# Perceiver block on one core: the row of maxima moved by DMA, one ring of queries, and a second buffer for the DMA-summed denominators

**Trace summary.** One profiled execution on the slowest core, in us unless ns is written; L12 is line 12 of the kernel. 1 busy time (PEld: TensorE's weight loads), 2 busy tenths in 40 slices (PEclk: granted clock), 3 DMA queues, 4 the chain that ended last, 5 costly groups with the idle time before them and its releaser, 6 DMA issues. The chain is left out here.

```text
span 1479.6 us, 20134 instructions
## 1 busy us (share of the span) xinstructions
PE 1413.4 (96%) x7580; PEld 918.9 (62%) x7580; DVE 861.6 (58%) x1356; ACT 711.7 (48%) x1292; POOL 785.1 (53%) x253
## 2 busy tenths in 40 slices
PE   7999999999899999999999999999999995979899
PEld 6678888888664555555555555555555432767677
DVE  5343433433486777787777778777877403455442
ACT  4222222222275666666666667666766673331211
POOL 5000000000087898889889888988988853222332
PEclk9999999999999999999999999999999997989999
DMA  8377576575456765776686677667766534210020
GB/s 274 110 240 226 172 220 197 181 238 179 163 139 162 183 169 154 171 183 174 161 183 169 168 172 185 175 155 172 180 169 156 115 86 147 85 58 1 29 86 29
DMA packets 102069, 230.03 MB, mean 155 GB/s; under 512 B 9889, under 2 KB 42913, under 8 KB 88546
## 3 DMA queue, kind: packets, MB, share of 16 engines
q1 hardware_dynamic: 92914, 162.86, 37.3%
q0 software_dynamic: 9072, 66.06, 20.1%
HBM read 102.14 MB, written 53.61 MB: 105 GB/s over the span
## 5 line engine op out<-in xcount | busy, mean ns | idle before, releaser
L740 DVE TENSOR_REDUCE parts<-pass 128x1 f32<-128x512 f32 x952 | 580.5, 681 | 182.1 <-PE pass L649 180.6
L779 POOL TENSOR_TENSOR pool_sum<-prob,pool_sum 128x2048 f32<-128x2048 f32 x124 | 577.3, 4656 | 30.4 <-ACT prob L811 21.2
L811 ACT ACTIVATE prob<-score 128x512 f32<-128x512 f32 x993 | 502.6, 626 | 122.7 <-PE score L670 122.0
L670 PE MATMUL score<-q,keys 97*128 97x512 f32 x993 | 406.2, 412 | 2.9 <-PEq L86 2.5
L649 PE MATMUL pass<-keys,q 96*128 96x512 f32 x952 | 379.6, 399 | 0.0
L776 POOL TENSOR_TENSOR pool_sum<-prob 128x2048 f32<-128x2048 f32 x16 | 73.0, 4562 | 463.3 <-ACT prob L811 463.3
L670 PEld LDWEIGHTS score<-q,keys 97*128 97x128 f32 x993 | 187.7, 189 | 153.3 <-issue 82.4
L683 PE MATMUL out_ps<-prob,vh 128*32 128x512 f32 x2048 | 244.4, 601 | 3.7 <-ACT prob L811 3.7
L649 PEld LDWEIGHTS pass<-keys,q 96*128 96x128 f32 x952 | 181.9, 191 | 28.7 <-issue 2.7
L251 ACT ACTIVATE khi<-proj,bk_sb 128x512 fp32r<-128x512 f32 x64 | 44.1, 690 | 217.7 <-PE proj L401 217.7
L683 PEld LDWEIGHTS out_ps<-prob,vh 128*32 128x32 f32 x2048 | 55.3, 109 | 125.3 <-issue 95.2
(11 more groups left out here) (202 smaller groups left out, 1366.8 us busy)
## 6 DMA issues: line engine op xcount, KB each, us to landing
dma_sum<-prob POOLq DMA_DIRECT2D x63, 1024.0 KB, 8.1
keys<-keys_high SPq DMA_DIRECT2D x112, 256.0 KB, 4.7
keys_high<-khi SPq DMA_DIRECT2D x16, 1024.0 KB, 4.4
keys_low<-klo SPq DMA_DIRECT2D x16, 1024.0 KB, 7.8
values<-o_part SPq DMA_DIRECT2D x16, 1024.0 KB, 8.8
vh<-values SPq DMA_DIRECT2D x32, 512.0 KB, 7.6
o_part<-in_ctxT SPq DMA_DIRECT2D x15, 1024.0 KB, 10.9
keys<-keys_low SPq DMA_DIRECT2D x56, 256.0 KB, 4.2
```

What stands on the lines that cost most here:

```text
L670: pe.matmul(score_bank(h, k)[:, :], keys[0:KM, u, k * P:(k + 1) * P], q2[0:KM, u, :], start=True, stop=True).then_inc(score_ready, 1)
L740: dve.tensor_reduce(parts[:, n % C, n // C:n // C + 1], pass1[n % UNIT_BANKS][:, :], AX.X, ALU.max).then_inc(part_done, 1)
L779: pool.tensor_tensor(total, four(q), total, ALU.add).then_inc(pool_added, 1)
L811: act.activation(prob[:, k % SLOTS, :], score_bank(h, k)[:, :], ACT.Exp, scale=1.0 / math.sqrt(HD)).then_inc(exp_done, 1)
```

**Timings so far.**

- time, median of 3 (lowest, highest): 1480.64 us (1479.3, 1482.27)
- profiled execution: time, span: 1481.34 us, 1479.6 us
- granted TensorE clock, mean: 0.982
- busy: PE, DVE, ACT, POOL: 96%, 58%, 48%, 53% of the span
- GpSimd's add of one B quad: 4.66 us mean, 9 in a head
- scores of 500 to 1100 us: 746, which is 64 in 51.5 us
- DMA queues, share of 16 engines: 37.3% (hardware), 20.1% (software, the D quads)

**Reference program.**

```python
q = query @ Wq + bq; k = key @ Wk + bk; v = value @ Wv + bv    # 512 x 512 and 8192 x 512
scores = einsum('bhqd,bhkd->bhqk', q, k) / sqrt(32)
attn = softmax(scores, axis=-1)
out = einsum('bhqk,bhkd->bhqd', attn, v) @ Wo + bo
```

**Modification.**

- The row of maxima of heads 1 to 15: VectorE writes the negated maxima to a tile `low` (128 x 4), and SyncE moves them into row 96 of the queries by four DMAs of 128 values of 4 bytes each. TensorE's four turning products and ScalarE's copy remain for head 0 alone.
- One ring `qs` of three heads of queries, read by units and scores alike, takes the place of `q1` and `q2` of two heads each; a head's queries are loaded once.
- Owners of a head's quads: 10 B, 4 D and 2 P quads become 10 B, 5 D and 1 P quad. The D quads are summed in two buffers in turn, and the first D quad of a head is quad 0 where it was quad 4. Of the last head 6 B, 3 D and 7 P become 5 B, 4 D and 7 P.
- The denominators use the bank of the unit issued two steps earlier.
- The constant `spread` is built at the start of `finish`, not in `project_context`.

```diff
-DEN_AT, TURN_AT = 12, 58
+DEN_AT = 12
-OWNER = "BBBBDBBDBBDBBDPP"
-LAST_OWNER = "BBBBDBBDPPDPPPPP"
+OWNER = "DBBDBBDBBDBBDBBP"
+LAST_OWNER = "DBBDBBDBPDPPPPPP"
...
 def dma_adds(h, q=QUADS - 1):
-    return 16 * (len(quads_of(OWNER, "D")) * h + sum(k <= q for k in quads_of(owners(h), "D")))
+    return 16 * (len(quads_of(OWNER, "D")) * (h // 2) + sum(k <= q for k in quads_of(owners(h), "D")))
...
-        dma_sum = sb("dma_sum", [P, 4 * S])
+        dma_sum = sb("dma_sum", [P, 2, 4 * S])
+        low = sb("low", [P, C], F32R)
...
-            return pass1[UNIT_BANKS - 1] if h >= H - 2 else pass1[(DEN_AT + AHEAD) % UNIT_BANKS]
+            return pass1[UNIT_BANKS - 1] if h >= H - 2 else pass1[DEN_UNIT % UNIT_BANKS]
+        DEN_UNIT = DEN_AT + AHEAD - 2
...
+            def move_row(h):
+                sp.wait_ge(part_done, PARTS * (h + 1))
+                for t in range(C):
+                    sp.dma_start(qs[KS:KM, h % 3, t * P:(t + 1) * P].bitcast(F32), low[:, t:t + 1].bitcast(F32)).then_inc(row_in, 16)
...
                 if h < H - 2:
                     sp.wait_ge(p1_ready, UNITS * (h + 1))
-                    load_q(q1, q1_in, h + 2, u)
+                    if h:
+                        sp.wait_ge(score_ready, KT * h)
+                    load_q(h + 2)
                 for c in range(LOADS):
+                    if h < H - 1 and c == LOADS - 1:
+                        move_row(h + 1)
...
-                if h < H - 2:
-                    load_q(q2, q2_in, h + 2, u)
...
-                if n == TURN_UNIT + UNIT_BANKS:
-                    pe.wait_ge(turn_copied, h)
-                if h > 1 and n == DEN_AT + AHEAD + UNIT_BANKS:
+                if h > 1 and n == DEN_UNIT + UNIT_BANKS:
                     pe.wait_ge(den_evac, h - 1)
...
-            def turn(h):
-                pe.wait_ge(part_done, PARTS * (h + 1) + (TURN_UNIT + 1 if h < H - 1 else 0))
-                for t in range(C):
-                    m = pe.matmul(turn_bank[0:1, t * P:(t + 1) * P], mx[:, t:t + 1], ident[:, :], start=True, stop=True)
-                m.then_inc(turned, 1)
...
                 if k == 0:
-                    if i:
-                        pe.wait_ge(q2_in[u], 48 * i)
-                    pe.wait_ge(turn_copied, h + 1)
+                    if h:
+                        pe.wait_ge(row_in, 16 * C * h)
+                    else:
+                        pe.wait_ge(turn_copied, 1)
...
             def denominators(h):
                 bank = den_bank(h)
-                pe.wait_ge(dma_added, dma_adds(h))
+                pe.wait_ge(dma_added[h % 2], dma_adds(h))
                 if h < H - 2:
-                    pe.wait_ge(part_done, PARTS * (h + 2) + DEN_AT + AHEAD + 1)
+                    pe.wait_ge(part_done, PARTS * (h + 2) + DEN_UNIT + 1)
...
-                    dve.wait_ge(turned, h)
-                    dve.tensor_reduce(mx[:, :], parts[:, :, :], AX.X, ALU.max).then_inc(part_done, 1)
+                    if h > 1:
+                        dve.wait_ge(row_in, 16 * C * (h - 1))
+                    dve.tensor_reduce(low[:, :], parts[:, :, :], AX.X, ALU.max, negate=True).then_inc(part_done, 1)
...
                 if n == 0:
-                    if h:
-                        pool.wait_ge(den_done, h)
-                    pool.dma_start(dma_sum[:, :], four(q)).then_inc(dma_added, 16)
+                    if h > 1:
+                        pool.wait_ge(den_done, h - 1)
+                    pool.dma_start(dma_sum[:, h % 2, :], four(q)).then_inc(dma_added[h % 2], 16)
                 else:
-                    pool.wait_ge(dma_added, dma_adds(h, q) - 16)
-                    pool.dma_start(dma_sum[:, :], four(q), accum_op=ALU.add).then_inc(dma_added, 16)
+                    pool.wait_ge(dma_added[h % 2], dma_adds(h, q) - 16)
+                    pool.dma_start(dma_sum[:, h % 2, :], four(q), accum_op=ALU.add).then_inc(dma_added[h % 2], 16)
...
-            def copy_turn(h):
-                act.wait_ge(turned, h + 1)
-                act.activation(q2[KS:KM, h % 2, :], turn_bank[0:1, 0:S], ACT.Copy, scale=-1.0).then_inc(turn_copied, 1)
```

More of the change, by code:

```diff
@@ L75, in norm_on_vector, with project_context @@
                           rstd[:, 2 * C + t:2 * C + t + 1], ALU.subtract, ALU.mult).then_inc(xn_ready, 1)
-def project_context(nc, ins, scratch, ident, ones, selectors, stacks, maxima, room):
+def project_context(nc, ins, scratch, ident, ones, sel32, stacks, maxima, room):
     khi_d, klo_d, qhi_d, qlo_d, v_d = scratch
-    keys, q1, q2 = stacks
+    keys, qs = stacks
     parts, mx, p1_ready, part_done, turned, turn_copied = maxima
-    sel32, spread = selectors
     with ExitStack() as ctx:
@@ L192, in _ @@
             for h in range(2):
[L193 to L196, removed]
+                for k, part in enumerate((qhi, qhi, qlo)):
+                    sp.dma_start(qs[k * HD:(k + 1) * HD, h, :].bitcast(F32),
+                                 part[h * HD:(h + 1) * HD, 0, :].bitcast(F32)).then_inc(q_stacked, 16)
             sp.dma_start(qhi_v, qhi.bitcast(F32)).then_inc(q_stored, 16)
@@ L227, in _ @@
                                         base=-HD * j, pattern=[[-1, HD]], channel_multiplier=1))
[L228 to L232, removed]
         @block.scalar
@@ L290, in _ @@
             act.wait_ge(turned, 1)
-            act.activation(q2[3 * HD:3 * HD + 1, 0, :], bank[0][0:1, :], ACT.Copy, scale=-1.0).then_inc(turn_copied, 1)
+            act.activation(qs[3 * HD:3 * HD + 1, 0, :], bank[0][0:1, :], ACT.Copy, scale=-1.0).then_inc(turn_copied, 1)
         @block.vector
@@ L391, in unit @@
                     if first:
-                        pe.wait_ge(q_stacked, 16 * 12)
+                        pe.wait_ge(q_stacked, 16 * 6)
                 if not (first and u == 0 and t < 2):
                     pe.wait_ge(part_done, n - 1)
-                pe.matmul(bank[6 + t % 2][:, :], q1[0:3 * HD, 0, t * P:(t + 1) * P],
+                pe.matmul(bank[6 + t % 2][:, :], qs[0:3 * HD, 0, t * P:(t + 1) * P],
                           keys[0:3 * HD, 0, bass.ds(b * KB, KB)], start=True, stop=True).then_inc(p1_ready, 1)
@@ L468, in early_unit @@
                 pe.wait_ge(part_done, EARLY[n] - 1)
-                pe.matmul(bank[6 + EARLY[n] % 2][:, :], q1[0:3 * HD, 1, t * P:(t + 1) * P],
+                pe.matmul(bank[6 + EARLY[n] % 2][:, :], qs[0:3 * HD, 1, t * P:(t + 1) * P],
                           keys[0:3 * HD, 1, c * KB:(c + 1) * KB], start=True, stop=True).then_inc(p1_ready, 1)
@@ L475, in last_unit @@
                 pe.wait_ge(part_done, LAST[t] - 1)
-                pe.matmul(bank[6 + LAST[t] % 2][:, :], q1[0:3 * HD, 0, t * P:(t + 1) * P],
+                pe.matmul(bank[6 + LAST[t] % 2][:, :], qs[0:3 * HD, 0, t * P:(t + 1) * P],
                           keys[0:3 * HD, 0, KEYS - KB:KEYS], start=True, stop=True).then_inc(p1_ready, 1)
@@ L552, in attend @@
         keys_in = [[sem(f"keys_in{u}{c}") for c in range(LOADS)] for u in range(2)]
-        q1_in, q2_in = ([sem(f"{n}_in{u}") for u in range(2)] for n in ("q1", "q2"))
+        q_in = [sem(f"q_in{j}") for j in range(3)]
         v_in = [sem("v_in0"), sem("v_in1")]
         score_ready, exp_done, pv_done = sem("score_ready"), sem("exp_done"), sem("pv_done")
-        pool_added, dma_added = sem("pool_added"), sem("dma_added")
+        pool_added, dma_added = sem("pool_added"), [sem("dma_added0"), sem("dma_added1")]
+        row_in = sem("row_in")
         den_fed, den_done, o_evac, den_evac, den_stored = sem("den_fed"), sem("den_done"), sem("o_evac"), sem("den_evac"), [sem("den_stored0"), sem("den_stored1")]
@@ L567, in den_bank @@
         def den_bank(h):
-            return pass1[UNIT_BANKS - 1] if h >= H - 2 else pass1[(DEN_AT + AHEAD) % UNIT_BANKS]
-        TURN_UNIT = (TURN_AT + AHEAD) % UNITS
-        turn_bank = pass1[TURN_UNIT % UNIT_BANKS]
+            return pass1[UNIT_BANKS - 1] if h >= H - 2 else pass1[DEN_UNIT % UNIT_BANKS]
+        DEN_UNIT = DEN_AT + AHEAD - 2
         def beside(h, k):
@@ L585, in rows, with load_q @@
                 return slice(h * HD, (h + 1) * HD)
-            def load_q(q, q_in, h, u):
+            def load_q(h):
                 for k, src in enumerate((qhi_d, qhi_d, qlo_d)):
-                    sp.dma_start(q[k * HD:(k + 1) * HD, u, :].bitcast(F32), src[rows(h), :]).then_inc(q_in[u], 16)
+                    sp.dma_start(qs[k * HD:(k + 1) * HD, h % 3, :].bitcast(F32), src[rows(h), :]).then_inc(q_in[h % 3], 16)
             def load_keys(h, u, c):
@@ L639, in unit @@
                 if i and n == 0:
-                    pe.wait_ge(q1_in[u], 48 * i)
+                    pe.wait_ge(q_in[h % 3], 48 * ((h + 1) // 3))
                 if n >= UNIT_BANKS:
@@ L644, in unit @@
                     pe.wait_ge(part_done, PARTS * (h - 1) + UNITS + n - UNIT_BANKS + 1)
-                if n == TURN_UNIT + UNIT_BANKS:
-                    pe.wait_ge(turn_copied, h)
-                if h > 1 and n == DEN_AT + AHEAD + UNIT_BANKS:
```

(50 more changed lines are left out.)

**Predicted.** TensorE was taken to bound the attention stage: 2.3 us won in each of 15 heads, 34 us, less costs, net about 1.7 us a head, 26 us. Predicted 1455 us, 8 in 10 between 1440 and 1483 us.

**Effect.** The kernel now needs 2.7% less time.

The changed kernel took 1440.84 us (median of 4 runs, 1438.71 to 1445.64) against 1481.03 us (median of 4, 1479.3 to 1482.27): a ratio of 0.9734, 95% interval 0.971 to 0.9758, 39 to 40 us less. The profiled execution after took 1439.1 us, its span is 1437.4 us, at a mean granted clock of 0.985 (0.982 before).

A forecast was written before the change was run, and what follows sets the result against it.

The forecast's parts named there:

- The turning: Attention stage, between a head's burst of values and the next score: turning the maxima costs nearly 0.9 us a head, won back.
- TensorE bounds the stage: Attention stage: TensorE shows almost no idle time apart from one wait, so what leaves its queue is time won, head by head.
- One P quad: Denominators on TensorE: one P quad a head leaves its queue, worth 0.9 us.
- The wait for the last D quad: Ahead of the denominators: 0.5 us a head goes, the last D quad being quad 12, not 13, with its own buffer.
- The costs: Each head, against the gain: 0.5 us of waiting on average for the row and 0.2 us for the denominators' bank.
- the bank of the denominators: Each head: it must be free two steps sooner, an estimated cost of 0.2 us a head.
- the row's landing: Row of maxima by DMA: a small load lands 4.3 us after issue, so 0.5 us of waiting on average.
- 4-byte pieces might land so late: Strongest opposite case: landing 7 us after the last issue, 4 us waiting a head, 60 us lost, near 1509 us; slower 0.19.
- GpSimd, predicted to stay just under TensorE's pace: Attention stage: nine adds of 4.66 us and five issues of 0.6 us, 45 us of a head of about 49 us.
- building the constant: Last stage: building the constant there should be hidden.

**Why the prediction was right, and where it was too small.**

The main cause: in the attention stage TensorE has almost no room, so each product taken from its queue shortens the time by about its own length. In twelve heads its work fell from 608.95 to 588.23 us and its idle time from 6.08 to 0.83 us, which is the whole 26 us by which they became shorter. The turning of the maxima (four products and a copy that made a row of them), put back alone, made the changed kernel 11 to 13 us slower; one quad of denominators returned from an accumulating DMA (a D quad) to TensorE's product with ones (a P quad) made it 9 to 13 us slower. The kernel before became 11 to 14 us faster when only its D quads were issued one quad earlier, without taking any product away, and some 3 us faster with only the late constant `spread`. Together these are 37 us by ratios to the kernel before and 43 us by medians, with one wait of TensorE counted in two of them; the change brought 39 to 40. The single ring of queries, the denominators' other bank and the last head's new quads were not tried alone.

The forecast was 1455 us, 26 us less, with 8 in 10 between 1440 and 1483 us. The 1440.84 us measured lie 0.84 us inside the lower end: the mechanism held, the size was half as large again as forecast.

- That TensorE bounds the stage and that its queue is what counts: right.
- The turning, predicted at nearly 0.9 us a head from the gap between the burst of values at a head's end and the next score: the gap fell by 0.86 us; put back alone, the turning cost 0.75 us a head over twelve heads.
- One P quad, predicted at 0.9 us: 0.90 us of TensorE's work a head when it was put back.
- The wait for the last D quad, predicted at 0.5 us a head and to go by an earlier last D quad and a second buffer: 0.44 us a head went. At the old kernel's work on TensorE the earlier order is enough: with the D quads at 3, 6, 9 and 12 and one buffer TensorE's idle time in twelve heads was 0.65 us. The order alone is not enough at a faster pace: the same D quads in two buffers, without the turning, left 3.4 us of waiting in twelve heads, where the changed kernel, whose D quads begin with quad 0, has 0.6 us. Whether the second buffer is needed for five D quads wasn't tried.
- The costs, predicted at 0.7 us a head (0.5 of waiting for the row of maxima, which now comes by DMA, and 0.2 for the bank of the denominators, which must be free earlier): this is the term that was mis-sized. TensorE's idle time after is 0.83 us in twelve heads, 0.07 us a head, and of that 0.2 us in all is put down to the row. For the row's landing the forecast took 4.3 us, the median of all 64 KB loads of queries. That median mixes two kinds: loads right behind key loads in the queue (7.1 us in one head) and loads with no key load right ahead of them (2.0 us; 1.9 us is the median of those left after the change). The row's DMAs stand like the second kind: in the head looked at, the key loads ahead of them were issued more than 6 us earlier and had landed. They land in 2.5 us (1.9 to 3.3), though an issue took 0.60 us and not 0.45. The first unit (a product of queries and keys for the maxima) that needs the bank starts 0.31 us after the score ahead of it in the head looked at, 0.08 us later than the usual 0.23 us; the busy times do not show such a delay as idle. With these small costs the steady head became 2.16 us shorter, not 1.7, about 7 us in 15 heads. (The forecast's own terms, 2.3 less 0.7, make 1.6 us.)
- That 4-byte pieces might land so late that every head waits 4 us: it didn't happen, but there is little room, since the next head's first score starts 4.9 us after the maxima are ready. The Trainium skill (DMA: Bandwidth & Descriptors, Why small descriptors are slow (HBM only)) says that transfers within SBUF don't pay the penalty of small descriptors. The row's 4-byte pieces go from SBUF to SBUF; their 2.5 us to landing, 0.6 us more than the 1.9 us of 64 KB query loads in the same kernel, does not speak against it, but no run here compares small pieces with large ones on one path.
- GpSimd, predicted to stay just under TensorE's pace with five issues of D quads and nine adds a head: right. In the twelve heads it was busy for 543.72 of 589.06 us, and its waits for exponentials show that it had caught up. The view of waits of that stretch after (us in total, times, longest):

```profile
POOL dma_sum L757 <- ACT prob L804: 22.8, 22, 1.9
...
POOL pool_sum L772 <- ACT prob L804: 11.4, 19, 1.0
...
POOL dma_sum L757 <- DMA dma_sum<-prob: 2.3, 3, 1.0
```

  It waited 2.3 us for an earlier D quad to land, and 34 us, 2.9 us a head, for exponentials.
- Missed altogether: the stall at the first denominators, a wait of 2.92 us and then 16 products in 3.50 us at a granted clock of 0.53 instead of 1.92 us, which gave that head 4.3 us more to win than a steady one; and the last stage, where building the constant was taken to be hidden and in fact gained 2.9 us, by moving GpSimd's addition behind VectorE's copies. The part of the slow clock, about 1.6 us, is not in every execution: with the late constant alone, whose attention stage is the same, those products waited 2.72 us and ran at the full clock. These two and some 2 us more in the last head are, with the 7 us above, the difference between the 26 us forecast and the 42 us between the two profiles (40 us by the medians).
- The 2 us in the last head are explained in part. There, before the change, 16 products ran at a granted clock of 0.56 in 3.38 us instead of 1.92, about 1.5 us lost; TensorE had been idle for 0.4 us until 1171.47, 2.6 us before they began. Such slow products with the values stand in the last head of all four profiles with turning (in three of them early in the head; in the one with only the late constant near its end, at 1216.39, after 1.72 us of idle time) and in neither of the two without. What sets it off isn't settled.

**What to carry to other kernels.**

Where one engine is busy from end to end, price a change by what leaves its queue, and look separately for the irregular first and last rounds, where a late producer can cost more than in the steady state. A small DMA can carry a result across partitions instead of a product and a copy, if the order of the work leaves some microseconds between its source and its use: take its landing time from DMAs that stand as it will in the queue, not from a median that mixes them with loads behind other loads. Before a buffer is added for a late sum, try issuing its last part earlier, and look again when the bounding engine has become faster.

**What the runs showed of the hardware.**

- A 16 x 128 copy on VectorE that takes 0.22 us by itself lasted 3.89 us beside GpSimd's addition of two 128 x 2048 tiles, which had started 0.67 us before it, and ended 0.1 us after it (1241.2 us). In the kernel after, where the addition began later, the longest of the four copies was 0.68 us. Not every VectorE instruction is held up so: the reciprocal of 128 x 128 just ahead of the copy ran 0.6 us into the same addition and took 0.95 us, as in the kernel after. The Trainium skill (SBUF — State Buffer, SBUF: two separate sides) says that GpSimd and VectorE, where VectorE's instruction is of a kind that needs it, share a pair of ports as an exclusive lock, held for a whole instruction by the one that starts first; the trace agrees.
- With one more accumulating DMA of 1 MB a head the DMA share of the steady heads rose from 0.71 to 0.82, and TensorE waited for the D sums for 0.6 us in twelve heads: DMAs took over work of the bounding engine at next to no cost that shows. The median landing of a D quad rose from 8.1 to 9.6 us, but not by the number of DMAs alone: with the earlier order alone, as many D quads as before and a share of 0.73, it was 9.0 us, and with five D quads and the turning put back, at a share of 0.82, 9.0 us too.
